# Routing stage of a mixture-of-experts kernel: softmax and expert choice of the next tile moved from a tile's fourth chunk to its third

### What does this kernel compute?

```python
def _L0_ffn_ref(x, w_router, we1, we3, we2, ws1, ws3, ws2):   # x is layer-normalised
    TOP_K = 4
    xt = x.reshape(T, D)
    probs = softmax(xt @ w_router, axis=-1)                   # 16 experts
    top_w, top_i = top_k(probs, TOP_K)
    top_w = top_w / sum(top_w, axis=-1, keepdims=True)
    cw = zeros((T, E)).at[arange(T)[:, None], top_i].add(top_w)
    ...                                                       # experts, weighted by cw
    shared = silu(xt @ ws1) * (xt @ ws3) @ ws2
    return shared / 5 + moe_out * (4 / 5)
```

### Which lines change?

In ScalarE's list `exponent(t + 1)` moves from the end of chunk 3 to the end of chunk 2. In VectorE's list `shift(t + 1)` and `choose(t + 1)` move from the end of chunk 3 to the end of chunk 2, behind `add_y`; `normalise(t + 2)`, which stood between them, stays in chunk 3, now ahead of `split_lo`. No operation is added, removed or changed in size; TensorE's, GpSimd's and the DMA queues' lists stay as they are.

```diff
@@ ScalarE's loop over tiles and chunks
                         if c >= 2:
                             split_hi(NC + 2 * t + c - 2)
-                        if c == 3 and t + 1 < TILES:
+                        if c == 2 and t + 1 < TILES:
                             exponent(t + 1)
@@ VectorE's loop over tiles and chunks
                         if c >= 2 and t > 0:
                             add_y(t - 1, c - 2)
+                        if c == 2 and t + 1 < TILES:
+                            shift(t + 1)
+                            choose(t + 1)
+                        if c == 3 and t + 2 < TILES:
+                            normalise(t + 2)
                         if c == 3:
                             split_lo(NC + 2 * t)
-                        if c == 3 and t + 1 < TILES:
-                            shift(t + 1)
-                            if t + 2 < TILES:
-                                normalise(t + 2)
-                            choose(t + 1)
```

### What does the profiler show before the change?

The page is one execution under the profiler, slowest core; times in us unless marked ns, Lnnn a source line. Parts: engine busy times, 40 slices in busy tenths (PEclk is TensorE's granted clock), DMA queues, the critical chain, the costliest instruction groups (busy, mean ns, idle before and its releaser), DMA issues. The chain is left out here.

```text
span 2906.6 us, 49366 instructions
## 1 busy us (share of the span) xinstructions
PE 2476.0 (85%) x15174; PEld 1604.0 (55%) x15190; DVE 1960.2 (67%) x5524; ACT 1446.0 (50%) x3366; POOL 1095.6 (38%) x1556
## 2 busy tenths in 40 slices
PE   6785998677799999968777994899679999996998
PEld 5664997344433333347667993677553333334776
DVE  5564887665688878756665884665568887874444
ACT  3332554222358778733334552343456877874443
POOL 4653444766422223316563446662131222230000
PEclk9887999888889999989988996999788999998999
DMA  3434554544634545343435554331373454534000
GB/s 116 151 115 132 179 179 157 176 148 149 163 72 87 116 94 103 95 144 120 149 133 163 178 177 160 91 114 51 127 182 73 82 116 94 103 95 153 30 32 27
DMA packets 251508, 350.78 MB, mean 121 GB/s; under 512 B 42437, under 2 KB 200694, under 8 KB 245110
## 3 DMA queue, kind: packets, MB, share of 16 engines
q1 hardware_dynamic: 212854, 242.71, 32.0%
q0 software_dynamic: 38400, 104.91, 10.1%
HBM read 196.80 MB, written 149.92 MB: 119 GB/s over the span
## 5 line engine op out<-in xcount | busy, mean ns | idle before, releaser
L1299 DVE CUSTOM_DVE_ANT_0 attn_heads_masked_s<-attn_heads_s_ps,attn_heads_causal 128x768 bf16<-128x768 f32 (+7 forms) x1024 | 726.5, 754 | 145.7 <-PE attn_heads_s_ps L1101 130.8
L1218 ACT ACTIVATE attn_heads_probs<-attn_heads_st_ps 128x512 f32<-128x512 f32 (+3 forms) x1536 | 663.1, 494 | 238.2 <-PE attn_heads_st_ps L1120 224.4
L1136 PE MATMUL attn_heads_o_ps<-attn_heads_probs,attn_v_sb 128*32 128x512 f32 (+3 forms) x3072 | 330.4, 503 | 0.2
L1609 POOL DMA_INDIRECT xs_dram<-moe_route_xn,rows_at x256 | 257.2, 1005 | 180.1 <-DVE rows_at L1877 108.2
L1043 POOL TENSOR_SCALAR_AFFINE_SELECT attn_heads_probs<-attn_heads_probs 128x512 f32<-128x512 f32 x256 | 163.3, 638 | 370.0 <-ACT attn_heads_probs L1218 364.9
L1120 PE MATMUL attn_heads_st_ps<-attn_heads_more_st 99*128 99x512 bf16 x960 | 261.6, 329 | 0.1
L1101 PE MATMUL attn_heads_s_ps<-attn_heads_more_st 96*128 96x512 bf16 (+1 forms) x960 | 246.7, 335 | 13.4 <-DMA attn_heads_more_st<-k_dram 8.3
L2105 POOL DMA_DIRECT2D ys_dram<-moe_expert_y_sb x288 | 157.5, 547 | 244.2 <-DVE moe_expert_y_sb L2223 244.1
L1120 PEld LDWEIGHTS attn_heads_st_ps<-attn_heads_more_st 99*128 99x128 bf16 x960 | 84.5, 97 | 213.1 <-ACT attn_heads_probs L1218 157.9
L2137 PE MATMUL moe_expert_gu_ps<-moe_w_hi,moe_expert_xT_hi 128*128 x576 | 189.5, 329 | 1.4 <-DVE moe_expert_xT_lo L2205 1.4
L1101 PE MATMUL attn_heads_s_ps<-attn_stack 96*128 96x512 bf16 (+2 forms) x576 | 157.6, 358 | 26.3 <-DVE attn_heads_row_max L1299 11.3
(11 more groups left out here) (276 smaller groups left out, 6128.1 us busy)
## 6 DMA issues: line engine op xcount, KB each, us to landing
moe_expert_x_sb<-xs_dram SPq DMA_DIRECT2D x288, 128.0 KB, 2.1
ys_dram<-moe_expert_y_sb POOLq DMA_DIRECT2D x288, 128.0 KB, 2.1
o_dram<-attn_heads_oT SPq DMA_DIRECT2D x64, 256.0 KB, 6.0
moe_route_w_raw<-in_L_ffn_we_dram SPq DMA_DIRECT2D x96, 128.0 KB
q_dram<-attn_proj_parts SPq DMA_DIRECT2D x32, 384.0 KB, 2.8
k_dram<-attn_proj_parts SPq DMA_DIRECT2D x32, 384.0 KB, 2.8
x_mid<-moe_route_x_sb SPq DMA_DIRECT2D x16, 512.0 KB
attn_v_sb<-o_dram SPq DMA_DIRECT2D x32, 256.0 KB
```

The lines of the kernel that those rows point to most:

```text
L1136: last = pe.matmul(o_ps[h * VW:(h + 1) * VW, use % OB, TILE - w:TILE], v_sb[:, at:at + VW], probs[:, G % NR, h, 0:w], start=(j == 0), stop ...
L1218: act.activation(probs[:, G % NR, h, 0:w], st_ps[:, v % NB, 0:w], ACT.Exp, scale=scale)\
L1299: dve.tensor_tensor_reduce(out=masked_s[:, use % 4, 0:w], in0=s_banks[:, at * TILE:at * TILE + w], in1=causal[:, SEQ - w:SEQ], scale=1.0, ...
L1609: pool.indirect_dma_start(xs_dram, bass.IndirectOffsetOnAxis(rows_at[:, n * SUB + s, k:k + 1], 0), xn[:, n % RX, s, :], None).then_inc(sca ...
```

### How fast was the old version?

| | |
|---|---|
| time before, median of 3 runs | 2897.75 us (2895.61 to 2902.35) |
| time of the profiled execution | 2908.34 us |
| its span | 2906.6 us |
| busy, share of the span: PE / PEld / DVE / ACT / POOL | 85% / 55% / 67% / 50% / 38% |
| routing stage, first and second time (windows read below) | 26 to 225 us and 1305 to 1500 us, about seven tiles each |

### Faster or slower?

The edit hardly moved the run time (-0.44%).

| | before | after |
|---|---|---|
| time, median of 20 runs each | 2909.98 us (2895.24 to 2922.95) | 2897.90 us (2874.59 to 2913.47) |
| ratio | | 0.9956 (95% interval 0.9941 to 0.9971) |
| span of the profiled execution | 2906.6 us | 2892.1 us |

The change makes the kernel 0.44% faster, 12.8 us by the interval's centre (8 to 17 us), where 36 us were forecast. With 20 runs the time before is also 12 us higher than the three runs showed from which the forecast started.

What follows compares the result with a forecast made beforehand. TensorE's waits were taken to count in the routing stage: about 45 us of rank waits plus 25 us of clock gave a 70 us bound; about half, 36 us, should remain, giving 2862 us, between 2842 and 2886.

Steps and rivals of the forecast that it cites:

- the price of the wait at the ranks: TensorE's wait at the rank matmuls in chunk 0 of each tile: 22.4 us a stage, about 45 us for two, removed.
- the clock behind it: Matmuls after the rank wait run at the lower clock: 1.8 us a tile, 25 us for 14 tiles, given back.
- half of the sum to remain: Of the 70 us bound, about half, 36 us, should remain as the next loop closes with shorter tiles.
- the seven waits that they were taken for: Rank waits in chunk 0, once in each of seven tiles, 16.1 + 6.3 = 22.4 us in the second stage.
- the slack that the forecast took it for: GpSimd's wait for row numbers, 40.4 us in a stage, read as slack in the loop through row numbers and scatter.
- TensorE to lose 1 to 2 us a tile at the transposes: Transpose behind the ranks: `normalise` waits for its deviation, so TensorE stands 1 to 2 us a tile.
- The way to the other side: VectorE stands at logits and exponential, chunk 3's hidden values come late, TensorE waits 4 us more a tile: 2915 us; slower 0.07.

### Why was the prediction wrong?

**Main cause.** While GpSimd issues a tile's 16 indirect transfers one after the other, about 1.26 us apart, TensorE's semaphores are raised microseconds late, and ScalarE and VectorE stand for work that the record shows as long done. The change took some 54 us of wait away at the ranks of both stages, but 22 us came back as new waits of TensorE, and half of what was won up to the last ranks (18.9 of 37.8 us) came back behind them, so that the kernel gained 12.8 us. With the same bytes sent by direct transfers in the second routing stage, no late signal was left there, and that stage's piece from the first ranks to the experts fell from 236.9 us to 199.6 in the old order and to 191.1 in the new one. So the order is worth 8.5 us a stage when signals come in time, and the indirect transfers cost 37 to 46 (one profiled execution of each kernel). Not all of that is late signals: 16 indirect transfers occupy GpSimd for 21.3 to 22.7 us in most tiles, longer than the 20.7 us that a tile of the new order takes with direct ones, so by these spans an estimated 0.6 to 2 us a tile would be left even with every signal in time.

**The step that failed: the price of the wait at the ranks, with nothing put down for the stretch behind the last ranks.** The forecast took TensorE's wait of 22.4 us a stage as the cost of choosing experts late, added 25 us for the clock behind it, and expected half of the sum to remain, 36 us. With the old order kept and only the indirect transfers replaced, the same wait was 9.7 us. More than half of it was made by late signals ahead of `shift`. The trace of the kernel before shows it in VectorE's timeline of one tile:

```profile
1349.51 0.69 DVE L1938 SCALAR_TENSOR_TENSOR moe_route_hid<-moe_route_gate,moe_route_u_ps 128x512 f32<-128x512 f32 x1 [4.18 <-remote]
...
1352.36 0.69 DVE L1955 TENSOR_TENSOR moe_route_x_sb<-moe_route_x_sb,moe_route_t_ps 128x512 f32<-128x512 f32 x1 [1.54 <-remote]
...
1353.83 0.28 DVE L1826 TENSOR_REDUCE moe_route_logit<-moe_route_r_ps 128x64 f32<-128x128 f32 x1
```

The logits' sum is late because VectorE stood 4.18 and 1.54 us for TensorE's signals from work long recorded as done; TensorE's wait at this tile's ranks was 4.36 us. Neither row was counted in the forecast. In six of this stage's seven later tiles VectorE stood 1.5 to 3.7 us at that addition (`x_sb`), just ahead of the logits' sum; with direct transfers in the old order it was 0.5 us.

The 22.4 us were also not the seven waits that they were taken for. They hold the wait at the first tile's ranks, 1.72 us, whose choice the change does not move, and the window stops just ahead of the longest one:

```profile
1500.02 0.19 PE L1646 MATMUL moe_route_r_ps<-moe_route_chosen,moe_route_earlier 128*128 128x16 bf16 x1 [7.37 <-issue]
```

The waits that could go were 28.1 us in this stage and 29.8 in the first. With direct transfers in the old order these seven waits were 7.4 us.

Nor was GpSimd's wait for row numbers, 40.4 us in a stage, the slack that the forecast took it for. In all four stages of the two kernels the last tile's row numbers came 8.6 to 10.2 us behind the end of the scatter ahead of them, so ranks that are counted sooner helped there only as far as that scatter ended sooner: 14.9 us sooner in the first stage and 7.4 in the second, against 21.3 and 16.5 at the ranks.

The page "Perfetto Trace Analysis" of the Trainium skill says, under "Tensor Engine Instruction (MATMUL, LD_WEIGHTS)", that the end which the profiler shows for a matmul is an estimate, and that the semaphore is updated only once the write is acknowledged. The traces here fit that, though they do not show why the difference grows to microseconds: with indirect transfers a gate matmul that the record ends at 1331.1 us let ScalarE go at 1334.57, and with direct ones no wait was ended by "remote".

**What held, and what was luck.** The wait at the ranks did go away, and TensorE came to the last tile's ranks 37.8 us sooner over the two stages. That this is about the forecast's 36 us is luck in part, as its terms came out otherwise. At the ranks some 54 us went, not 45; 22 us came back, 8 of them at the transposes and 12 at the down matmuls; and TensorE's busy time fell by 5.8 us (158.7 to 153.2 and 155.5 to 155.2). That is the most that the clock can have given back of the 25 us put down for it, though the granted clock of the second stage rose from 0.91 to 0.94.

**What was given back, and where.** The forecast expected TensorE to lose 1 to 2 us a tile at the transposes, to a `normalise` that waits for its deviation. TensorE did wait 1.7 to 2.0 us a tile there, but 1.2 to 1.3 of these stood in the kernel before too, and `normalise` itself is the releaser in the record for 4.2 us a stage in either kernel. In the profiled execution after, 18.9 of the 37.8 us came back behind the last ranks: there ScalarE stood 15.93 us at one late signal, and the last row numbers came 17.9 and 19.2 us behind the ranks instead of 11.5 and 8.9. With direct transfers this gap was 6.4 us in either order. Two other orders of VectorE's list brought no more: with row numbers found one chunk earlier the kernel took 2899.42 us (0.9965 of the kernel before), with `choose` behind chunk 3's product 2897.14 (0.9972), and with the change as it is 2897.90 (0.9956).

**The way to the other side.** That VectorE's standing at the exponential would make chunk 3's hidden values late, at 4 us a tile, came true in small part: TensorE's new waits at the down matmuls were 12 us over both stages, 0.9 us a tile. With `choose` behind the hidden values they were 5.5 us, but the time stayed as it was, and with direct transfers the new order had no such wait. The 2915 us named for this way did not follow from its figures either: 14 times 4 us on top of 2897.75 would be 2954.

**What stays open.** By what path back-to-back indirect transfers make TensorE's signals late was not shown, nor whether the signals are late or TensorE's work ends later than recorded; that its rank matmuls came 0.7 to 2.1 us apart at the last tile, with nothing on record to wait for, fits the second as well. The number of packets is not it (47.5 against 47.1 a transfer) and GpSimd's busy time is not it (120.28 us of 149 busy with half-size direct transfers, no late signal). That indirect transfers write to scattered rows, and the direct ones in their place to 128 rows in a row, was not taken apart; with a direct transfer behind every indirect one, half of the writes were still scattered and the lateness was gone. Nor does any run show whether the recording takes part: where signals come late, some have no record at all (77 of 89 of TensorE's are there). How the change's 12.8 us split between the stages is open in part. With indirect transfers the new order's tiles took 175.9 to 185.6 us from one stage and execution to another. The whole piece of the first stage took 228.6 to 239.6 us in four executions of the new order and 248.8 and 249.8 in two of the old, so the gain there is clear of this scatter; for the second stage there is one execution of each, 236.9 and 237.0 us.

### What carries over to other kernels?

A wait has a price only once it is known what made its releaser late: follow it back one step further, and look for idle time whose release the profile can't match to a recorded end. Here such waits ("remote" on a single core) stood on two engines at once, and reordering moved much of them from one place to the next; what they had in common, TensorE's signals during a scatter, would have been worth finding before pricing any of them. And follow a stage to its end, since time won ahead of the last tile is kept only if the chain behind it, here row numbers, scatter and pads, starts sooner too. When a total comes out near the forecast, check its terms one by one: here three of them were off and nearly cancelled (54 us for 45, 6 for 25, and 22 lost for 34).

### What did the runs show of the hardware?

- Sixteen indirect transfers from GpSimd in a row went with semaphore updates of TensorE, and of no other engine, that came 3 to 6 us late in the tile shown (gate recorded done at 1331.1 and passed on at 1334.57, up at 1332.5 and 1338.21), with a wait of up to 15.93 us elsewhere, and with TensorE's matmuls 0.7 to 2.1 us apart at the last tile. Direct transfers of the same bytes went with none, at 0.54 us of GpSimd each instead of 0.96.
- Eight indirect and eight direct transfers in turn went with no late signal and with tiles of 20.7 us, as with sixteen direct ones.
- In stretches with indirect transfers some semaphore updates have no record: over 1310 to 1440 us of the kernel before, 75 records for 86 updates of TensorE and 109 for 167 of VectorE; with direct transfers 103 for 103 and 199 for 199.
